# Idle TensorE passes in routing, in both combines and in the second layer's preparation

## The diff under test

A helper issues a number of bfloat16 matmuls of a 128x128 tile of ones with the first columns of the stored rows, into PSUM that nothing reads. It is called in four places: at the start of the second layer's preparation (40 passes of 256 columns), at the end of the second layer's routing (14 passes of 512 columns, in a PSUM tile of their own), and at the start of the mixing in both combines (16 passes of 256 columns each). Nothing else changes.

```diff
@@ prepare
         def tensor(pe, beside=lambda: None):
+            if L > 0:
+                self.keep_clock(ps_r[:, 0, 0:D], 40)
             pe.wait_ge(s_ld, n_loads)
@@ before route
+    def keep_clock(self, ps_idle, count):
+
+        for _ in range(count):
+            self.nc.tensor.matmul(ps_idle, self.ones_bf[:], self.xt[:].rearrange("p w c t -> p (w c t)")[:, 0:ps_idle.shape[1]].bitcast(BF16), start=True, stop=True)
+
@@ route
             ps_route = psb("ps_route", [P, 512])
+            ps_idle = None if shared else psb("ps_idle", [P, 512])
@@ route, tensor
                     ranks_and_totals()
                     for i in range(PARTS):
                         pairs(i)
+                    self.keep_clock(ps_idle[:], 14)
@@ combine, tensor
+                self.keep_clock(ps_mix[:, BANKS - 1, D:512], 16)
                 for t in range(DIAGS):
                     mix(t)
```

## What the kernel has to compute

```python
x = x + tanh(g_xattn[0]) * L0_xattn(layernorm(x), ctx, ctx, mask0, ...)
x = x + tanh(g_ffn[0])   * L0_ffn(layernorm(x), ...)   # 2 shared + 15 routed experts, top 3, plus its input
x = x + tanh(g_xattn[1]) * L1_xattn(layernorm(x), ctx, mask1, ...)
x = x + tanh(g_ffn[1])   * L1_ffn(layernorm(x), ...)   # 8 routed experts, top 2
# one expert: gelu(x @ W1 + b1) @ W2 + b2, hidden size 512
```

## The kernel as it stood

| what | value |
|---|---|
| time, median of 3 runs | 845.36 us (844.22 to 849.46) |
| profiled execution: its own time | 847.52 us |
| profiled execution: its span | 845.8 us |
| TensorE (PE) busy | 744.2 us, 88% |
| VectorE (DVE) busy | 569.1 us, 67% |
| ScalarE (ACT) busy | 404.7 us, 48% |
| GpSimd (POOL) busy | 388.6 us, 46% |
| mean granted TensorE clock | 0.939 |
| TensorE waits, first combine's loads | 7.2 us |
| TensorE waits, last parameter load | 5.4 us |
| TensorE waits, first gathered tile, second layer | 6.0 us |
| TensorE waits, second combine's loads | 6.3 us |

### Its profile

The page is one execution under the profiler, slowest core; times in us unless marked ns, Lnnn a source line. Parts: engine busy times, 40 slices in busy tenths (PEclk is TensorE's granted clock), DMA queues, the critical chain, the costliest instruction groups (busy, mean ns, idle before and its releaser), DMA issues. The chain is left out here.

```text
span 845.8 us, 17227 instructions
## 1 busy us (share of the span) xinstructions
PE 744.2 (88%) x5328; PEld 571.1 (68%) x5328; DVE 569.1 (67%) x1191; ACT 404.7 (48%) x833; POOL 388.6 (46%) x419
## 2 busy tenths in 40 slices
PE   4699999699997999999999679499998159999977
PEld 2578888556664777777777448388887137777756
DVE  2678888799862666666666354379998756666643
ACT  2166666466673444444444414176776114444434
POOL 2535563545545456565665200434453335665630
PEclk9999999989998999999999867799999569999998
DMA  5103222141435545554545362113323312222219
GB/s 167 53 27 94 94 89 94 57 151 56 129 116 162 149 161 166 158 167 155 165 158 166 108 207 75 50 35 114 103 95 100 156 38 70 83 81 83 83 57 299
DMA packets 53345, 96.59 MB, mean 114 GB/s; under 512 B 9383, under 2 KB 32299, under 8 KB 53133
## 3 DMA queue, kind: packets, MB, share of 16 engines
q1 hardware_dynamic: 43564, 69.00, 26.0%
q0 software_dynamic: 9696, 26.49, 9.2%
HBM read 75.88 MB, written 19.58 MB: 113 GB/s over the span
## 5 line engine op out<-in xcount | busy, mean ns | idle before, releaser
L1074 POOL DMA_INDIRECT expert_rows_out<-l_e_y,dest_of_slot x101 | 99.7, 987 | 123.2 <-DVE l_e_y L1202 123.2
L1118 PE MATMUL l_e_ps_y<-weights,l_e_hh 128*128 x808 | 137.8, 273 | 0.4 <-DVE l_e_hl L1193 0.4
L1155 ACT CAST l_e_hh<-l_e_ps_t 128x512 f16<-128x512 f32 x101 | 59.1, 585 | 137.1 <-PE l_e_ps_t L1109 137.1
L1100 PE MATMUL l_e_ps_h<-weights,l_e_xh 128*128 x404 | 122.0, 384 | 2.6 <-DVE l_e_h_pre L1185 2.0
L785 POOL DMA_INDIRECT l_xin<-rows_normalised,row_of_slot x101 | 99.0, 981 | 42.7 <-issue 36.4
L1118 PE MATMUL l_e_ps_y<-weights,l_e_hl 128*128 x404 | 110.1, 273 | 0.0
L1193 DVE TENSOR_TENSOR l_e_hl<-l_e_ps_t,l_e_hh 128x512 f16<-128x512 f32 x101 | 69.9, 692 | 32.5 <-ACT l_e_hh L1155 32.3
L1118 PEld LDWEIGHTS l_e_ps_y<-weights,l_e_hh 128*128 128x128 f16 x808 | 79.0, 98 | 9.0 <-issue 0.9
L620 PE MATMUL l_ps_ta<-l_vals,weights 128*128 128x102 f32 (+1 forms) x640 | 78.0, 277 | 0.0
L1100 PE MATMUL l_e_ps_h<-weights,l_e_xl 128*128 x202 | 77.6, 384 | 0.0
L620 PEld LDWEIGHTS l_ps_ta<-l_vals,weights 128*128 128x128 f32 (+1 forms) x640 | 74.1, 192 | 0.2
(11 more groups left out here) (206 smaller groups left out, 1559.4 us busy)
## 6 DMA issues: line engine op xcount, KB each, us to landing
weights<-in_weights SPq DMA_DIRECT2D x32, 512.0 KB, 3.8
l_e_b<-in_biases SPq DMA_DIRECT2D x62, 256.0 KB, 3.3
d_stage<-in_weights SPq DMA_DIRECT2D x18, 512.0 KB, 4.2
weights<-expert_rows_out SPq DMA_DIRECT2D x16, 384.0 KB, 5.1
rows_normalised<-l_rows_n SPq DMA_DIRECT2D x32, 128.0 KB, 1.7
weights<-expert_rows_out SPq DMA_DIRECT2D x16, 256.0 KB, 5.9
weights<-in_biases SPq DMA_DIRECT2D x1, 3072.0 KB, 11.0
x_all<-in_x SPq DMA_DIRECT2D x4, 512.0 KB, 7.5
```

Source lines behind the costliest of these rows:

```text
L1074: nc.gpsimd.indirect_dma_start(self.yg, bass.IndirectOffsetOnAxis(ap=self.dest_of_slot[:, c:c + 1], axis=0), y[:, c % 2, :], None).then_in ...
L1100: mm = nc.tensor.matmul(ps_h[:], part[:, t % 2, c, :], weight(t, w, c * HID, HID), start=(c == 0 and part is xh and w == 0), stop=(c == DC ...
L1118: mm = nc.tensor.matmul(ps_y[:, t % 2, 0:D], part[:, t % 2, c, :], weight(t, w, DC * HID + c * D, D), start=(c == 0 and part is hh and w = ...
L1155: nc.scalar.copy(hh[:, t % 2].rearrange("p c t -> p (c t)"), ps_t[:]).then_inc(hh_ready, 1)
```

## Timing with the edit

Run time went down by 0.54%.

| | before | after |
|---|---|---|
| median | 847.99 us (843.74 to 853.53, 20 runs) | 843.63 us (840.22 to 849.67, 20 runs) |
| ratio to before | | 0.9946, 95% interval 0.9923 to 0.9970 |
| profiled execution: own time, span | 847.52, 845.8 us | 846.01, 844.3 us |
| mean granted clock | 0.939 | 0.953 |
| TensorE busy | 744.2 us | 752.6 us |

The kernel is 0.54% faster: 847.99 x 0.0054 = 4.6 us, with 2.5 to 6.5 us inside the interval. The runs of one kernel lie up to 10 us apart, so two single executions say little of their whole difference (1.5 us here); their stretches say more.

The account below looks back on a forecast made before the run. Where the change acts, TensorE was taken to wait on transfers or run at half clock. Gains of 4.3 (keys and values), 2 (first expert tile) and 0.3 us (last combine) sum to 6.6, giving 838.8 us, range 831.5 to 844.5.

Parts of the forecast that it names:

- Keys and values: Second layer's preparation: keys and values ran at half clock; starting them at full clock saves about 4.3 us.
- the faster first mixing: First combine: first mixing, 7.63 us, 5.1 at full clock, gains nothing, as the parameter load sets what follows.
- Rows and mixing: Behind the values: no gain counted, as the clock should fall among narrow passes; 4.2 and 2.2 us if it held.
- The first expert tiles: Second layer's routing: 14 passes fill the 6.04 us pause, so the first expert tile starts at full clock, worth 2 us.
- The last combine: Last combine: held by saturated transfers, so only 0.3 us gained.
- 110 idle passes: All idle passes together: 3 to 8 us of added TensorE work, all ahead of loads that land when they did.
- a likely miss that the clock falls ahead of the keys: Ahead of the keys: the clock falls before 497 us, giving 843 us.
- Its other case: Idle passes outlast their pauses at half clock, delaying keys, first expert tile and last mixing about 1 us each: 848 us.

## Afterwards

### Why the prediction was right or wrong

The forecast was 838.8 us, 6.6 us less than the 845.36 us then known. The change brought 4.6 us (ratio 0.9946, 0.9923 to 0.9970) and a median of 843.63 us. That is in the range and faster, as forecast, but the gain was oversized by 2 us, just outside the interval. The starting point was low too: with 20 runs the kernel before takes 847.99 us.

The main cause of the gain is the clock under the second layer's keys and values. With the 40 passes ahead of them alone, the kernel gained 2.6 us (ratio 0.9969, 0.9946 to 0.9993), and in its trace keys to rows took 5.12 us instead of 8.93. The other 2 us of the 4.6 are not traced to a place by the times. Routing's passes alone (ratio 0.9998) and the second combine's alone (1.0005) showed nothing that can be measured.

Term by term:

- Keys and values, forecast 4.3 us: this is the mis-sized term. The prediction had the idle passes end at about 496 us and the keys start at full clock. That end was reckoned behind a slow first mixing, and left about 1 us to the last parameter load. In the change the mixing's own idle passes brought it from 7.63 to 5.57 us, so the 40 passes ended 2.75 us before the parameters had landed (at 495.76 us, but in this execution the load landed at 498.51, not at 497.04), and the clock was down for the keys (2.42 us, unchanged); keys to rows gained 2.1 us in the trace. The prediction had set the faster first mixing down as worth nothing; in the traces it costs the keys their clock: with passes in the first combine the pause was 2.75 and 3.12 us and the keys took 2.42 and 2.37 us, and with none there it was 0.21 and 1.41 us and they took 1.32 us both times. The medians do not resolve that (ratio 0.9946 with all four places, 0.9969 with the 40 alone, overlapping intervals), and the combine's passes were not tried by themselves.
- Besides, what stood before was not always the slow case. In two of the four traces with no passes ahead of the keys, the clock rose among the values by itself (bias pass 0.65 us instead of 1.13); in the one of them with the old order, keys to the second layer's first matmul took 39.9 us instead of 43.5. The prediction took one execution for the rule. Over three traces without the 40 passes and two with them this stretch averages 42.4 and 39.9 us: 2.5 us where 4.3 had been forecast.
- Rows and mixing, forecast nothing: borne out. Rows 8.33 us (8.40 before), mixing 18.54 (18.23). The reason given was that the clock, high at the keys, would fall among the rows, as narrow passes count for little. That once down it stays down while they run holds in every trace of the old order, but that they bring it down is not shown: it fell 0.1 us behind their start in the changed kernel and 1.1 us behind it with the 40 passes alone. With the rows moved behind the mixing and the 40 passes kept, mixing took 15.78 us, against 17.82 behind the rows; without passes the same new order gave 18.64, as the clock fell in the 2.05 us pause ahead of the mixing with no row run, and the rows behind it then ran 4.39 us at full clock. Two 256-column passes ahead of each row pass did not bring the clock back in the one execution that was traced. What of all this decides on the clock is open.
- The first expert tiles, forecast 2 us: 0.5 us in the trace (6.95 to 6.46 us to the first transposition). The first tiles come with pauses, and the clock fell again about 2.5 us behind the first in two of the three traces with these passes; in the third it held, and the stretch took 5.40 us. Over the three (6.46, 6.46, 5.40 us) and the five without (6.95 to 8.17) the means differ by 1.3 us. The prediction also had the clock come back near 692.6 us before; it read 0.50 up to 693 and 0.89 in 693 to 694.
- The last combine, forecast 0.3 us: 0.7 us in the trace (25.7 to 25.0 us from the last expert matmul to the end), 0.5 us between the means of the three traces with passes there (25.0 to 25.7) and the five without (25.6 to 26.8).
- The prediction counts 110 idle passes and 3 to 8 us of work. The diff has 86 (40, 14 and twice 16), and in the trace they took about 15 us. The sum does not use either figure.

An estimate from the traces, 2.5 + 1.3 + 0.5 = 4.3 us, is near the 4.6 us measured; the last two terms are argued from traces and not shown by the times. The prediction named as a likely miss that the clock falls ahead of the keys, at 843 us. That is what the changed kernel's trace shows, but the closeness of 843 to 843.63 us is in part luck: the figure starts from 845.36 us where 20 runs give 847.99, and holds nothing for keys and values, where the trace gained 2.1 us. Its other case, passes that outlast their pause at half clock, came true in the last combine as far as the start goes: they began after the clock had fallen and ended at 826.4 us, and the mixing started 7.0 us behind the experts instead of 6.3. But the clock was back at full 7.0 us behind the experts instead of 9.7, so this trace shows no loss from it. The Trainium skill, "TensorE: Matmul & The Clock Gate", Part 1, says that the default is the low clock and that activity releases it. The same part of the Trainium skill's page has the point of the rise differ from run to run, with when the first matmul falls. The traces agree that it differs: the same bias passes of the values took 1.13 and 0.65 us in kernels that were alike up to there. What it hangs on, no run here shows.

### What to carry to other kernels

Here idle passes paid, as far as the times can tell, in one of the three places tried alone, where they reached up to the work that follows (pauses of 0.21 and 1.41 us kept the clock, 2.75 and 3.12 us did not). Whether that work keeps the clock matters as much: look at the granted clock in the first microseconds behind them, and at pauses and narrow passes next in line. Tune them together, since passes that speed up one stage move the end of the next filler: here those in the combine opened a pause of 2.75 us, and the keys behind it ran at half clock. First ask whether the slow narrow work can go where TensorE waits anyway: moving the rows behind the mixing, with no idle pass at all, gave a ratio of 0.9935 (0.9912 to 0.9958), 5.5 us, about as much as the whole change (0.9946, 0.9923 to 0.9970).

### What the runs showed of the hardware

TensorE can be busy without a pause and stay at 1.2 GHz: in passes with 34 or 51 columns on 77 rows it did so for 8.4 us, and in one execution for 14 us with a pair of 256-column bfloat16 passes ahead of each narrow pair. The narrow passes do not take the clock at once where it is high: in one trace they ran 4.39 us at 2.4 GHz, in another the clock fell about 3 us behind their start. In 256-column fp32 mixing that began at 1.2 GHz, 2.4 GHz came within 3 to 6 us each time. A pause of 2.05 us was enough to see the clock fall in one trace (at 0.55 in the 2 us around it), and in another it stayed at 1.00 through a pause of the same length.

The clock's steps do not fall at the same place from run to run, and a stretch took up to 3.6 us more or less for it (39.9 and 43.5 us for the same instructions). The kernel before spread over 842.1 to 852.2 us in 35 runs; that the clock's steps make this spread is not shown.
